# Attention's middle batches written out, and the second norm's steps moved between engines

### What is the reference?

```python
mod = (silu(c) @ wmod).reshape(8, 6, 1, -1)
sa, ca, ga, sb, cb, gb = (mod[:, i] for i in range(6))
ga, gb = (sign(g) * maximum(abs(g), 0.25) for g in (ga, gb))      # sign(0) is 1
h = layernorm(x) * (1 + ca) + sa
x = x + ga * attention(h, wqkv, wo)      # rotary positions, causal softmax
h = layernorm(x) * (1 + cb) + sb
x = x + gb * sum(( silu(h @ Wg[e]) * (h @ Wu[e]) ) @ Wd[e] for e in range(8))
```

### Which lines change?

On TensorE, VectorE, ScalarE and GpSimd the loop over batches 1 to 6 becomes six copies of its body; SyncE keeps its loop. On ScalarE, head 12's modulation, which frees the `pair` banks, is placed ahead of the exponentials, and the copy into the high halves stays behind them; VectorE's low halves follow one head later. The addition of epsilon and the product of mean, -1 and the inverse deviation go from VectorE to GpSimd, where two small constant tiles are set once.

```diff
+            eps_rows = sb(st, "eps_rows", [P, TT])
+            minus_rows = sb(st, "minus_rows", [P, TT])
...
-                    batch(0, True)
-                    with pe.Fori(1, B - 1) as b:
-                        batch(b, False)
-                    batch(B - 1, False, True)
+                    heads(0, range(H), True)
+                    for b in range(1, B - 1):
+                        heads(b, range(H), False)
+                    heads(B - 1, range(H), False, True)
...   (the same on VectorE, ScalarE and GpSimd)
                         last.then_inc(agg_done, 1)
-                        dve.wait_ge(agg_done, b + 1)
-                        nc.vector.tensor_scalar(var_eps[:, 0:TT], mean_var[:, 0:TT, 1], EPS, None, ALU.add).then_inc(var_done, 1)
-
-                    def shifts(b):
-
-                        dve.wait_ge(rstd_done, b + 1)
-                        nc.vector.scalar_tensor_tensor(shift[:], mean_var[:, 0:TT, 0], -1.0, rstd[:, 0:TT],
-                                                       ALU.mult, ALU.mult).then_inc(shift_done, 1)
...   (VectorE, in the heads)
                             elif h % HG == 2:
+                                if not first and g == 3:
+                                    dve.wait_ge(hlo_done, b)
                                 rotate(b, g + 2, Q, turn(b, h - 1))
...
-                            if not first and h == 10:
-                                shifts(b - 1)
-                            if not first and h == 3 * HG:
+                            if not first and h == 3 * HG + 1:
                                 modulated_lo(b - 1)
...   (VectorE, behind the last batch)
-                    shifts(B - 1)
...   (ScalarE)
                         last.then_inc(pair_free, 1)
+
+                    def shifted_hi(b, t):
+
                         act.wait_ge(pair_free, t + 1)
                         nc.scalar.activation(flat(hT_hi[:, bass.ds(b, 1), :, :].rearrange("p b k s -> p b (k s)")),
                                              flat(h32), ACT.Copy).then_inc(hhi_done, 1)
...
+                            if not first and h == 3 * HG:
+                                modulated_hi(b - 1, turn(b, h - 1), rope_no(b, g if last else g + 1, K) + 1)
                             exponents(b, h)
                             probabilities_hi(b, h)
                             if not last or h + 1 < H:
                                 cap(b, h + 1)
                             if not first and h == 3 * HG:
-                                modulated_hi(b - 1, turn(b, h - 1), rope_no(b, g if last else g + 1, K) + 1)
+                                shifted_hi(b - 1, turn(b, h - 1))
...   (GpSimd)
                     def deviations(b):
 
+                        pool.wait_ge(agg_done, b + 1)
+                        nc.gpsimd.tensor_tensor(var_eps[:, 0:TT], mean_var[:, 0:TT, 1], eps_rows[:], ALU.add).then_inc(var_done, 1)
+                        nc.gpsimd.tensor_tensor(shift[:], mean_var[:, 0:TT, 0], minus_rows[:], ALU.mult).then_inc(minus_done, 1)
                         pool.wait_ge(var_done, b + 1)
                         nc.gpsimd.tensor_tensor(rstd[:, 0:TT], var_eps[:, 0:TT], neg_half[:, 0:TT], ALU.pow).then_inc(rstd_done, 1)
+                        pool.wait_ge(minus_done, b + 1)
+                        pool.wait_ge(rstd_done, b + 1)
+                        nc.gpsimd.tensor_tensor(shift[:], shift[:], rstd[:, 0:TT], ALU.mult).then_inc(shift_done, 1)
...
+                    nc.gpsimd.memset(eps_rows[:], EPS).then_inc(rows_set, 1)
+                    nc.gpsimd.memset(minus_rows[:], -1.0).then_inc(rows_set, 1)
                     nc.gpsimd.memset(v_hi[:], 1.0).then_inc(v_ready, 1)
+                    pool.wait_ge(rows_set, 2)
```

More of the change, by code:

```diff
@@ L495, in adaln_block_kernel @@
                 ctx_part ctx_split x_loaded x1_done x1_stored bn_done2 agg_done var_done2 rstd_done2 xhat_done2
-                h32_done2 hhi_done2 p_hi_done p_lo_done v_hi_done ct_full hlo_done2 shift_done""".split()
+                h32_done2 hhi_done2 p_hi_done p_lo_done v_hi_done ct_full hlo_done2 shift_done minus_done rows_set""".split()
             (pair_full, pair_free, rope_sum, rope_hi, rope_lo, q_stacked, k_stacked, v_ready,
@@ L499, in adaln_block_kernel @@
              ctx_part, ctx_split, x_loaded, x1_done, x1_stored, bn_done, agg_done, var_done, rstd_done, xhat_done,
-             h32_done, hhi_done, p_hi_done, p_lo_done, v_hi_done, ct_full, hlo_done, shift_done) = (sem(st, n) for n in names)
+             h32_done, hhi_done, p_hi_done, p_lo_done, v_hi_done, ct_full, hlo_done, shift_done, minus_done, rows_set) = (sem(st, n) for n in names)
             rows_out = (sem(st, "q_rows_out"), sem(st, "k_rows_out"))
@@ L748, in transposes, with heads @@
                         last.then_inc(pair_full, 1)
-                    def batch(b, first, last=False):
-                        for h in range(H):
+                    def heads(b, which, first, last=False):
+                        for h in which:
                             g = h // HG
@@ L1107, in _ @@
                     modulated_hi(B - 1, turn(B, 2), rope_no(B - 1, G - 1, K) + 1)
+                    shifted_hi(B - 1, turn(B, 2))
                 @block.gpsimd
```

### What did one profiled run look like?

The page is one execution under the profiler, slowest core; times in us unless marked ns, Lnnn a source line. Parts: engine busy times, 40 slices in busy tenths (PEclk is TensorE's granted clock), DMA queues, the critical chain, the costliest instruction groups (busy, mean ns, idle before and its releaser), DMA issues.

```text
span 3119.6 us, 53197 instructions
## 1 busy us (share of the span) xinstructions
PE 2908.2 (93%) x20112; PEld 1604.0 (51%) x20112; DVE 1885.6 (60%) x3412; ACT 958.6 (31%) x1455; POOL 944.4 (30%) x682
## 2 busy tenths in 40 slices
PE   3799989889899579999999999999999999999999
PEld 3467767667667434444444444444444444444444
DVE  7666657566566356555656556656655655565656
ACT  2466555555555321111111111111111111111112
POOL 3377666676667212101201111111110210120120
PEclk8899999999999789999999999999999999999999
DMA  3333232333334020100000010010010010000002
GB/s 135 102 110 101 85 115 84 103 99 93 103 89 132 26 101 0 41 1 0 17 25 1 0 41 1 0 41 1 0 41 1 0 41 1 0 34 7 0 0 95
DMA packets 93181, 145.21 MB, mean 47 GB/s; under 512 B 6352, under 2 KB 54480, under 8 KB 92880
## 3 DMA queue, kind: packets, MB, share of 16 engines
q1 hardware_dynamic: 93008, 142.64, 14.9%
HBM read 100.67 MB, written 41.94 MB: 46 GB/s over the span
## 4 chain that ended last, share of the span: by engine, by line
PE 64%; issue 0%; DVE 0%; DVEq 0%; ACT 0%; ACTq 0%
PE bank L80 21%; PE bank L81 21%; PE bank L82 21%; DVE x_all L1404 0%; PE bank L1280 0%; DVEq L1187 0%; ACT yT L1307 0%; DVE acc L1330 0%; DVEq L1399 0%; DVEq L1404 0%; ACT silu_t L1292 0%; ACTq L1297 0%; DVEq L1401 0%; ACT L1290 0%; ACTq L1307 0%
## 5 line engine op out<-in xcount | busy, mean ns | idle before, releaser
L1288 ACT ACTIVATE silu_t<-bank,g_unscale 128x512 f32<-128x512 f32 x512 | 352.1, 688 | 1636.6 <-PE bank L82 1636.6
L1317 DVE SCALAR_TENSOR_TENSOR mid<-bank,mid_scale,silu_t 128x512 f32<-128x512 f32 x512 | 384.2, 750 | 773.7 <-PE bank L82 773.7
L1114 POOL TENSOR_TENSOR p_lo<-p,p_hi 128x1280 f16<-128x1280 f32 x128 | 341.0, 2664 | 259.8 <-ACT p_hi L1021 245.1
L80 PE MATMUL bank<-hT_hi,w_even 128*128 (+1 forms) x1024 | 389.3, 380 | 8.6 <-ACT silu_t L1292 7.6
L1322 DVE TENSOR_TENSOR mid_lo<-mid,mid_hi 128x512 f16<-128x512 f32 x512 | 384.0, 750 | 17.6
L81 PE MATMUL bank<-hT_lo,w_even 128*128 (+1 forms) x1024 | 389.3, 380 | 0.0
L82 PE MATMUL bank<-hT_hi,w_even 128*128 (+1 forms) x1024 | 389.2, 380 | 0.0
L81 PE MATMUL bank<-hT_lo,w_odd 128*128 (+1 forms) x1024 | 388.3, 379 | 0.0
L82 PE MATMUL bank<-hT_hi,w_odd 128*128 (+1 forms) x1024 | 388.3, 379 | 0.0
L80 PE MATMUL bank<-hT_hi,w_odd 128*128 (+1 forms) x1024 | 388.3, 379 | 0.0
L1320 DVE CAST mid_hi<-mid 128x512 f16<-128x512 f32 x512 | 261.3, 510 | 17.6
(11 more groups left out here) (187 smaller groups left out, 5088.6 us busy)
## 6 DMA issues: line engine op xcount, KB each, us to landing
rows<-qk_split SPq DMA_DIRECT2D x64, 512.0 KB, 3.5
w_even<-rows SPq DMA_DIRECT2D x128, 256.0 KB, 4.2
w_even<-rows SPq DMA_DIRECT2D x128, 128.0 KB, 2.6
w_f<-wg SPq DMA_DIRECT2D x10, 1024.0 KB, 5.3
w_f<-wu SPq DMA_DIRECT2D x10, 1024.0 KB, 7.7
w_f<-wd SPq DMA_DIRECT2D x10, 1024.0 KB, 9.8
x_all<-x SPq DMA_DIRECT2D x8, 512.0 KB, 9.0
x_t<-x SPq DMA_DIRECT2D x8, 512.0 KB, 6.9
```

The source lines that it names most:

```text
L80: nc.tensor.matmul(out, s[0], m[0], start=first, stop=False)
L1114: nc.gpsimd.tensor_tensor(p_lo[:, h % 2, :], p32[:, h % 2, :], p_hi[:, h % 2, :], ALU.subtract).then_inc(p_lo_done, 1)
L1288: nc.scalar.activation(silu_t[:, j % RING], g_bank[j % 2][:], ACT.Silu, scale=g_unscale[:, p:p + 1]).then_inc(silu_done, 1)
L1317: nc.vector.scalar_tensor_tensor(mid32[:, j % 2], u_bank[j % 2][:], mid_scale[:, p:p + 1], silu_t[:, j % RING], ALU.mult, ALU.mult).then_i ...
```

### What were the times without the change?

| | |
|---|---|
| median of three runs | 3118.36 us (3114.76 to 3120.59) |
| profiled execution | 3121.81 us, span 3119.6 us |
| mean granted TensorE clock | 0.975 |
| TensorE matmuls busy | 2908.2 us, 93% |
| VectorE busy | 1885.6 us, 60% |
| ScalarE busy | 958.6 us, 31% |
| GpSimd busy | 944.4 us, 30% |

### What was predicted before the run?

TensorE was taken to bound the attention stage. Gains of 17.3 + 18.3 + 21 + 5 = 62 us, less some 5 us for reappearing waits, gave 57 us and 3061 us, expected range 3044 to 3083 us.

### Faster or slower?

Run time went down by 1.5%.

| | before | after |
|---|---|---|
| median | 3119.18 us | 3071.82 us (3071.30 to 3073.42) |
| ratio | | 0.9851 (95% interval 0.9837 to 0.9865) |
| profiled span | 3119.6 us | 3069.8 us |
| mean granted TensorE clock | 0.975 | 0.979 |

The account below looks back on a forecast made before the run.

Parts of the forecast that it names:

- TensorE bounds attention, and what it saves there comes off the end: Attention stage: TensorE works 75 of 78 us unstalled, 68 with both stalls; its savings shorten the kernel, feed-forward being untouched.
- The loop boundaries: At five loop boundaries TensorE waits only for its own instructions; writing out the loop saves 17.3 us in all.
- The modulation in head 12: In six batches TensorE waits about 3.0 us for ScalarE's modulation; placing it before the exponentials saves 18.3 us in all.
- The waits that reappear: Some 5 us deducted from the summed gains for waits that come back, mainly on probabilities.
- The clock: Both stalls leave TensorE at a lower granted clock in attention; 3.5 us a batch, about 21 us over six, returned.
- The small steps: The norm's variance and shift steps, moved from VectorE to GpSimd, which has idle time: 5 us gained over six batches.
- The way to be slower: Sixfold longer instruction stream starves engines: three 3.5 us stalls in each of six batches, about 3135 us; chance of slower 0.02.

### Why was the prediction right in its direction and its range, and 10 us too high?

The kernel became 47.4 us faster, mainly because the loop over the six middle batches was written out: alone, that made it 35.8 us faster.

**TensorE bounds attention, and what it saves there comes off the end: right.** The kernel went from 3119.18 to 3071.82 us. The profiled span fell by 49.8 us: 29.9 us less time in which TensorE had no matmul, and 19.9 us less for the same 20112 matmuls.

**The loop boundaries: right, and the main cause.** The forecast was that TensorE's five waits at the loop's jump, 17.3 us in all, would go with the clock they cost. With the six batches written out and nothing else changed, the kernel took 3084.27 us, 35.8 us less than before, and the waits put down to issue were gone. Written out on TensorE alone it still took 30.1 us less, so the jump in TensorE's own instructions is the wait's cause. The trace shows what the wait holds: a packet of instructions that takes 0.91 to 2.06 us lies in each of the five waits, each wait is 2.1 to 2.2 us longer than its packet, and with the loop gone from TensorE alone the instruction packets fell from 141 to 128. The Trainium skill, in "Runtime: NRT & Kernel Launch", section "Instruction fetch mechanics", says that prefetch is sequential and that a taken branch beyond the window at hand must first fetch its target. The traces agree: such a fetch in each wait of 3.1 to 4.2 us at a jump back, and no such wait where the code runs straight on.

**The modulation in head 12: the wait went, most of its worth did not stay.** The forecast took all of TensorE's 18.3 us of waiting for ScalarE's modulation, and the clock behind it, as gain. The wait did vanish. But the modulation moved alone, with its low halves a head later, made the kernel only 8.0 us faster. The step that failed is that the move of these low halves was left out of the sum. VectorE used to make them in head 12 in 1.2 us. In head 13 they start beside GpSimd's low halves of the probabilities and take 3.66 us, from 427.25 to 430.91 us in one batch. GpSimd ends its own instruction at 429.83, and 1.08 us remain, about the time that the subtraction takes undisturbed. In the last batch VectorE started first: its subtraction took 1.22 us, and GpSimd's instruction took 3.47 us instead of 2.62. So whichever of the two starts second is held until the other is through. In the six batches in which it was VectorE, the context's low halves come late, and TensorE waits 1.9 us for them in head 14, followed by matmuls of 0.63 instead of 0.38 us. With those low halves on GpSimd and all else as in the change, that wait was gone and the kernel took 3052.58 us, 19.2 us less than the change itself; that run took the work off VectorE altogether, so the share of the holding alone is read from the timelines: 2.4 us a batch, more than the wait of 1.9 us.

The Trainium skill bears on it in "SBUF — State Buffer", section "Who interferes with whom": a VectorE instruction with two SBUF inputs contends with a GpSimd instruction that reads SBUF, and the order of issue decides which of the two blocks. This subtraction has two SBUF inputs, and the trace agrees in both orders: VectorE held for 2.58 us where GpSimd started first, GpSimd held for 0.98 us where VectorE did.

**The waits that reappear: about right for the kind named, wrong in kind.** The forecast deducted 5 us, mainly for waits on probabilities. Those, with the context behind them, grew by 2.5 us. The wait on the context's low halves grew by 8.5 us, from 10.8 to 19.3 us, and was not foreseen; six waits of 0.7 us went and six of 1.9 us came. The exponentials behind the modulation did have the slack that was claimed: they still stood behind it in the kernel with the low halves on GpSimd, and head 14 had no wait.

**The clock: right in the sum, in part by luck.** Forecast were 21 us returned, 3.5 us a batch for both kinds of wait together. The matmuls took 19.9 us less. But with the loop written out alone they already took 17.2 us less, and with the modulation moved alone only 5.0 us. The parts do not belong to the waits one by one. From 120 to 950 us the granted clock stood at 0.50 for 47.6 us before, and for 10.2 us with the loop written out alone: the lower clock was gone from the boundaries, but also from behind two of the waits for the modulation, which were all still there. With the modulation moved alone it was 37.4 us, with the whole change 17.0 us, five times behind the new wait in head 14, and with the low halves on GpSimd besides it was none. One part larger and one smaller than assumed made the sum agree.

**The small steps: too small.** The forecast was 5 us; moved alone they gave 10.2 us (about 7 to 15 us). VectorE's two steps took 2.14 and 2.37 us for four elements a row, and each ended within 0.1 us after a GpSimd instruction that it overlapped; with no GpSimd instruction beside them they took 0.17 and 0.16 us. On GpSimd the addition and the products take 0.2 us each. The waits on maxima and on context halves, mostly of tenths, fell by 10.1 us together.

**The way to be slower: mispriced, and it did not come.** For an instruction stream that starves the engines, with three waits of 3.5 us in each of six batches, the forecast gave 3135 us. Its own terms give more: 63 us of waits, and some 37 us of lower clock at its ratio of 21 us for 35.6 us of waiting, on top of 3061 us, an estimate of about 3160 us. With the loop written out no wait put down to issue was left.

So the sum came out 10 us high. The largest error was the low halves that moved one head and met GpSimd; writing out the loop and the small steps, which both gave more than their terms, made up for part of it, and that the sum came so near is in part luck. The three parts alone add to 54.0 us against 47.4 us together; whether they really hinder each other or the intervals of some 3 to 5 us make the difference is open.

### What carries over to other kernels?

When an operation is moved, price everything that moves behind it: list the instructions tied to it by a semaphore, and see in the timeline what the partner engine does at their new place. A VectorE instruction that takes far longer than the same one elsewhere in the trace, as 2.14 against 0.17 us here, may be held by GpSimd: compare its end with the end of GpSimd's instruction beside it. A wait of TensorE's that is put down to issue at a loop's head went here when the loop was written out on TensorE, and its worth was the wait and the slower matmuls behind it.

### What did the runs show of the hardware?

- A jump back to the head of TensorE's long loop body cost 3.1 to 4.2 us, with an instruction packet of 0.91 to 2.06 us inside each wait, and six bodies in a row ran without any wait put down to issue.
- With the loop alone written out, 17.3 us of such waits went and the same matmuls took 17.2 us less as well, nearly as much again. In the kernel before, the granted clock was 0.50 (1.2 GHz) from 459.2 to 463.0 us, right behind a wait of 3.14 us at a jump; in the kernel after it was 0.50 from 434.9 to 436.0 us, behind a wait of 1.92 us, and wide matmuls took 0.63 us there and 0.38 us at full clock.
- The same subtraction over 128x1024 elements took 1.2 us on VectorE undisturbed, 3.66 us where GpSimd's subtraction had started 0.04 us earlier, and 2.13 us on GpSimd itself. Where VectorE had started 0.24 us earlier, it took 1.22 us and GpSimd's 3.47 instead of 2.62 us.
- A VectorE step on four elements a row took 2.14 us beside a GpSimd instruction and 0.17 us without one.
